# A straight-line pipeline of 128 tiles written as a loop of eight-step bodies on every engine

**Profiler page.** One profiled execution on the slowest core, in us unless ns is written; L12 is line 12 of the kernel. 1 busy time (PEld: TensorE's weight loads), 2 busy tenths in 40 slices (PEclk: granted clock), 3 DMA queues, 4 the chain that ended last, 5 costly groups with the idle time before them and its releaser, 6 DMA issues.

```text
span 3254.1 us, 48516 instructions
## 1 busy us (share of the span) xinstructions
PE 3045.3 (94%) x16506; PEld 2465.5 (76%) x16506; DVE 2651.4 (81%) x5644; ACT 2638.6 (81%) x4114; POOL 1827.9 (56%) x2455
## 2 busy tenths in 40 slices
PE   6999999999999999999999999999999999999997
PEld 5777777777777777777777777777777777777776
DVE  4788888888888888887888888888888888888885
ACT  4888888878888888888788888888887888888785
POOL 2655655555565556555555655565555556555653
PEclk9999999999999999999999999999999999999999
DMA  2433433343343334333433433344334334333433
GB/s 86 80 75 68 81 78 69 71 81 76 69 77 77 75 69 81 78 69 72 81 75 69 77 77 74 69 81 78 69 72 81 75 69 77 77 74 69 81 75 67
DMA packets 96201, 244.17 MB, mean 75 GB/s; under 512 B 8659, under 2 KB 46548, under 8 KB 95956
## 3 DMA queue, kind: packets, MB, share of 16 engines
q0 software_dynamic: 53248, 201.34, 34.3%
q1 hardware_dynamic: 42708, 39.73, 4.0%
HBM read 22.94 MB, written 16.78 MB: 12 GB/s over the span
## 4 chain that ended last, share of the span: by engine, by line
PE 74%; issue 11%; DVE 10%; ACT 2%; DMA 1%; POOL 1%; SPq 0%; POOLq 0%; DVEq 0%
PE banks L510 66%; DVE x_out L810 8%; PE banks L559 4%; ACT mix L651 2%; PE banks L583 2%; PE banks L587 2%; PE banks L515 1%; DMA wexp<-wexp 1%; DVE dens L815 1%; DVE rden L821 1%; POOL sums L400 0%; DMA sums<-in_L_ffn_keys_dram 0%; SPq L344 0%; DVE last_down L818 0%; DVE at L806 0%
## 5 line engine op out<-in xcount | busy, mean ns | idle before, releaser
L400 POOL TENSOR_TENSOR sums<-scores 128x1024 f32<-128x1024 f32 x512 | 1076.4, 2217 | 391.4 <-ACT scores L632 391.4
L810 DVE SCALAR_TENSOR_TENSOR x_out<-y_sb,rstd,x_mid 128x256 f32<-128x256 f32 x128 | 562.9, 4398 | 25.5 <-POOL rstd L386 25.5
L510 PEld LDWEIGHTS banks<-xn2T,wupT 128*128 128x128 f32 x4096 | 477.4, 192 | 9.1 <-DVE state L842 2.7
L510 PE MATMUL banks<-deT,xn2T 128*128 128x512 f32 x1024 | 481.5, 593 | 0.0
L510 PE MATMUL banks<-xn2T,wupT 128*128 128x128 f32 x4096 | 478.2, 275 | 1.9 <-DVE state L842 1.9
L510 PE MATMUL banks<-wdownT,hT 128*128 128x256 f32 x2048 | 465.1, 381 | 0.0
L510 PE MATMUL banks<-ue,gT 128*128 128x256 f32 x2048 | 463.0, 380 | 0.0
L386 POOL TENSOR_TENSOR rstd<-var_eps,minus_half 128x1 f32<-128x1 f32 x512 | 284.5, 557 | 309.1 <-ACT mix_sq L658 168.6
L510 PEld LDWEIGHTS banks<-wdownT,hT 128*128 128x128 f32 x2048 | 391.7, 191 | 52.8 <-issue 0.5
L510 PEld LDWEIGHTS banks<-ue,gT 128*128 128x128 f32 x2048 | 390.1, 190 | 52.8 <-issue 0.5
L559 PE MATMUL banks<-v_one,sk_nat 128*128 128x258 f32 x512 | 141.7, 400 | 161.6 <-ACT mix L651 161.6
(11 more groups left out here) (140 smaller groups left out, 7628.1 us busy)
## 6 DMA issues: line engine op xcount, KB each, us to landing
wexp<-wexp POOLq DMA_DIRECT2D x128, 1024.0 KB, 7.9
wexp<-wexp POOLq DMA_DIRECT2D x128, 512.0 KB, 4.6
x_in<-_attn_hidden_states_dram SPq DMA_DIRECT2D x128, 128.0 KB, 2.2
out_dram<-x_out SPq DMA_DIRECT2D x128, 128.0 KB, 1.7
wexp<-in_L_ffn_W_up_dram SPq DMA_DIRECT2D x1, 1024.0 KB, 8.0
prob<-in_L_ffn_down_embed_dram SPq DMA_DIRECT2D x1, 1024.0 KB, 10.5
ue<-in_L_ffn_up_embed_dram SPq DMA_DIRECT2D x1, 1024.0 KB, 12.6
wexp<-in_L_ffn_W_down_dram SPq DMA_DIRECT2D x1, 1024.0 KB, 12.7
```

Of the source, the lines that this page charges most:

```text
L400: return nc.gpsimd.tensor_tensor(sums[:, k, :, :], scores[:, k, 0:XIN].unsqueeze(2).broadcast_to([P, XIN, NKEYS]), scores[:, HEADS + k, :] ...
L510: last = nc.tensor.matmul(out, lhs(c), rhs(c), start=(start and c == 0), stop=(stop and c == chunks - 1))
L810: nc.vector.scalar_tensor_tensor(x_out[:, :], y_sb[:, 0:D], rstd[:, LN_Y, t[7] % 2:t[7] % 2 + 1], x_mid[:, t[7] % SLOTS, :], ALU.mult, ALU ...
```

**Timings so far.**

| what | value |
|---|---|
| median of 3 runs | 3258.09 us (3256.08 to 3258.97) |
| the profiled execution | 3255.82 us, its span 3254.1 us |
| instructions in the span | 48516 |
| PE busy | 3045.3 us, 94% |
| PEld busy | 2465.5 us, 76% |
| DVE busy | 2651.4 us, 81% |
| ACT busy | 2638.6 us, 81% |
| POOL busy | 1827.9 us, 56% |
| chain that ended last, by engine | PE 74%, issue 11%, DVE 10%, ACT 2% |
| granted TensorE clock | 0.996 of full speed |

**Computes.**

```python
x = x + layernorm(attn(layernorm(x)))        # causal linear attention, chunks of 128
x = x + layernorm(ffn(layernorm(x)))         # dense FFN + product-key experts

# attn: per chunk, sq = elu(q)+1, sk = elu(k)+1, carry S_kv (256x256) and z (256)
num = tril(sq @ sk.T) @ v + sq @ S_kv;   den = rowsum(tril(sq @ sk.T)) + sq @ z
local = num / max(den, eps);             S_kv += sk.T @ v;   z += sk.sum(0)
out = (g * (sq @ memory) / max(sq @ memory_norm, eps) + (1 - g) * local) @ w_o.T

# ffn: dense = silu(h @ W_up.T) @ W_down.T     (inner width 1024)
# experts: 4 heads; scores of 2 x 64 keys, the 8 best of their pairwise sums,
#          weight silu((h . down_embed[e]) * softmax(scores)[e]), summed over up_embed[e]  (1024 experts)
```

**Modification.**

`pipeline` now writes the first 16 steps and the last 7 as before, and the 112 steps between them as a loop on each engine: 14 rounds of a body with eight steps. `Tile` stands for a tile number in the loop, the loop's register plus a constant. Taken modulo 2, 4 or 8 it gives a constant, so the buffer addresses are constants; the values of the waits are register expressions, and so are the chunk numbers in the addresses of the two DMAs that touch `hidden` and `out`. Inside the loop the waits under `if not steady` are absent. `alone(eng)` is a semaphore increment of its own that stands between a wait and the instruction behind it; the diff adds it ahead of DMAs, `bn_aggr` and `max`.

```diff
         def wait(eng, s, value, most=None):
-            value = value if most is None else min(value, most)
-            if value > 0:
-                eng.wait_ge(s, value)
+            if not isinstance(value, int):
+                eng.wait_ge(s, value + 0 if isinstance(value, Tile) else value)
+            elif value > 0:
+                eng.wait_ge(s, value if most is None else min(value, most))
...
-        def pipeline(body):
-
-
-            for step in range(TILES + STAGES - 1):
-                body([t if 0 <= t < TILES else None for t in range(step, step - STAGES, -1)],
-                     STAGES + SLOTS <= step < TILES)
+        PERIOD = BATCH
+        FIRST = (STAGES + SLOTS + PERIOD - 1) // PERIOD * PERIOD
+
+        @dataclass(frozen=True)
+        class Tile:
+            loop: object
+            shift: int
+
+            def __add__(self, n):
+                return self.loop + (self.shift + n) if self.shift + n else self.loop + 0
...
+            def __rmul__(self, n):
+                return (self + 0) * n
+
+            def __mod__(self, n):
+                assert PERIOD % n == 0
+                return self.shift % n
+
+            def __floordiv__(self, n):
+                assert n == PERIOD
+                return ((self + 0) >> (PERIOD.bit_length() - 1)) & (CHUNKS - 1)
+
+        def pipeline(eng, body):
+
+
+            def peeled(step):
+                body([t if 0 <= t < TILES else None for t in range(step, step - STAGES, -1)], False)
+
+            for step in range(FIRST):
+                peeled(step)
+            with eng.Fori(FIRST, TILES, PERIOD) as i:
+                for step in range(PERIOD):
+                    body([Tile(i, step - k) for k in range(STAGES)], True)
+            for step in range(TILES, TILES + STAGES - 1):
+                peeled(step)
...
                     sp.wait_ge(s_x_out_ready, t[7] + 1)
+                    alone(sp)
                     sp.dma_start(out_tiles[:, chunk_of(t[7]), seq_of(t[7]), :], x_out[:, :]).then_inc(s_x_stored, 16)
...
                     pool.wait_ge(s_last_expert_added, t[5] + 1)
+                    alone(pool)
                     pool.dma_start(wexp[:, 1::2, :], wexp[:, 0::2, :], accum_op=ALU.add).then_inc(s_head_pairs_summed, 16)
...
                     dve.wait_ge(s_x_mid_stats, t[4] + 1)
+                    alone(dve)
                     nc.vector.bn_aggr(mv[:, LN_M, t[4] % 2, :], stats[:, LN_M, t[4] % 2, :]).then_inc(s_x_mid_moments, 1)
...
                     dve.wait_ge(s_route_scores_ready, t[4] + 1)
+                    alone(dve)
                     for k in range(HEADS):
...
                     dve.wait_ge(s_candidates_ready, t[4] + 1)
+                    alone(dve)
                     for k in range(HEADS):
...
-            pipeline(body)
+            pipeline(dve, body)
```

More of the change, by code:

```diff
@@ L3 @@
 from contextlib import ExitStack
+from dataclasses import dataclass
 import math
@@ L284, in sandwich_kernel, with __sub__ @@
         STAGES = 8
-        def pipeline(body):
-            for step in range(TILES + STAGES - 1):
-                body([t if 0 <= t < TILES else None for t in range(step, step - STAGES, -1)],
-                     STAGES + SLOTS <= step < TILES)
+        PERIOD = BATCH
[6 more added lines that the diff above has]
+                return self.loop + (self.shift + n) if self.shift + n else self.loop + 0
+            def __sub__(self, n):
+                return self + (-n)
+            def __rmul__(self, n):
[16 more added lines that the diff above has]
+                peeled(step)
         def seq_of(t):
@@ L358, in body @@
                         wait(sp, s_x_mid_ready, t[0] - 3)
+                        alone(sp)
+                    alone(sp)
                     sp.dma_start(x_in[:, t[0] % SLOTS, :], x_tiles[:, chunk_of(t[0]), seq_of(t[0]), :]).then_inc(s_x_loaded, 16)
-            pipeline(body)
+            pipeline(sp, body)
             sp.wait_ge(s_x_stored, 16 * TILES)
@@ L454, in body @@
                     power(LN_O, t[3] % 2).then_inc(s_mix_rstd, 1)
-            pipeline(body)
+            pipeline(pool, body)
         @block.tensor
@@ L600, in body @@
                     last.then_inc(s_qk_in_psum, 1)
-            pipeline(body)
+            pipeline(pe, body)
         @block.scalar
@@ L701, in body @@
                     nc.scalar.activation(wexp[:, 1, :], prob[:, 1, :], ACT.Silu).then_inc(s_head_1_weights_ready, 1)
-            pipeline(body)
+            pipeline(act, body)
         @block.vector
```

**Outcome.** Change in run time: +0.84%.

| | before | after |
|---|---|---|
| median | 3258.30 us (3256.08 to 3258.97, 4 runs) | 3286.27 us (3281.34 to 3287.87, 4 runs) |
| profiled execution | 3255.82 us, span 3254.1 us | 3287.75 us, span 3286.0 us |
| PE busy | 3045.3 us | 3052.9 us |
| granted TensorE clock | 0.996 | 0.994 |

The kernel is slower: ratio 1.0084, interval 1.0067 to 1.0102, or 28 us.

What follows compares the result with a forecast made beforehand. The prediction took bare TensorE work to bound most of the step and the hand-over circle the rest. It added 22 us for register waits and 18 us for jumps to 3258, giving 3298 us, eight times in ten between 3200 and 3370.

Steps and rivals of the forecast that it cites:

- TensorE sets most of the step: In the 24.84 us steady step, TensorE was taken as busy nearly throughout, its bare work setting most of the time.
- the circle through `x_out`, `dens`, `rden` and `mix`: Hand-over chain back to TensorE, said to set the rest of the step; TensorE waits about 1.3 us a step for `mix`.
- The two rows read as equally long: Profile rows ahead of `dens`: `x_out` on VectorE, 4.46 us, was taken to last just as long as GpSimd's last two `sums`.
- Register arithmetic costs 0.05 us at each of four hand-overs: Register waits count only at four hand-overs on the circle: 0.2 us a step, 22 us over 112 looped steps.
- A jump costs 2 us, two thirds of it visible: At 13 jumps to the loop's head, instructions are fetched anew; TensorE's queued work hides part, so 18 us show.
- The 1.2 us read from the queue's row: Time per instruction fetch, taken from 132 fetches at 0.3% of 16 engines' span; with start-up, 2 us a jump.
- Strongest way to the other side: GpSimd's `sums` delayed, `x_out` ahead at 0.4 us, TensorE's pause gone: 146 us saved, about 3150 us; chance of faster 0.25.

**Why the sum came out near but its steps did not.**

The main cause of the 28 us is that TensorE's loop body of eight steps is not kept near the engine. At each of the 13 jumps back its first instructions are fetched anew, and TensorE stands still for 1.4 to 2.05 us, 22.8 us in all. With TensorE alone put back to straight-line code the kernel took 3259.14 us (ratio 1.0008 to before), with TensorE alone looped 3285.93 us (1.0087), and with a loop body of four steps on every engine, 27 jumps and four of the eight sequences left out 3259.15 us (1.0006), its TensorE instruction queue moving 21 packets in place of 155.

The Trainium skill, page "Runtime: NRT & Kernel Launch", section "Instruction fetch mechanics", says that a taken branch to instructions outside those at hand forces a DMA fetch before execution goes on; the thirteen pauses agree, 1.75 us each. The page gives TensorE room for 2,048 instructions. An estimate by it: eight steps of 128 matmuls and 128 weight loads are 2,048 before any wait is counted, just too many, and four steps 1,024. The two traces agree with that: eight steps of the looped kernel show 2,125 TensorE instructions, waits and register work included, and are fetched anew, while four steps, 1,065, are not. No run here searched for the limit. The page also speaks of two fetched pages of 256 instructions as the window; four steps fill four such pages and were still not fetched again, and there the measurement decides.

Point by point:

- *TensorE sets most of the step, the circle through `x_out`, `dens`, `rden` and `mix` the rest.* This fits: an ordinary step took 24.85 us after and 24.84 before, with the same 1.3 us wait for `mix`. No run changed the circle itself. The two rows read as equally long, `x_out` and the two `sums` beside it, are 4.46 and 4.17 us.
- *Register arithmetic costs 0.05 us at each of four hand-overs, 22 us in all.* This step failed. With every engine looped but only one round, so that all register waits stayed and no jump was left, the kernel took 3260.69 us (1.0009, interval 1.0000 to 1.0019) and its ordinary step 24.84 us. The unchanged step says that the arithmetic is over before the wait that ends last; how the engine arranges it no run shows. The argument that most of it is hidden was in the prediction; that the four hand-overs are exempt from it was not supported by a row.
- *A jump costs 2 us, two thirds of it visible, 18 us in all (13 x 2 x 2/3 is 17.3).* Right mechanism, term too small: the thirteen steps with a jump are 28.6 us too long, 2.2 us each. From the start of the fetch to the next matmul 2.5 to 3.05 us pass, not 2, and queued matmuls cover 0.4 to 1.1 us of that. The visible share was right, 1.75 of 2.77 us on average. The pauses are 22.8 us; 2.2 us more are the usual overlap of 0.17 us that the first matmul behind each pause lacks. The 1.2 us read from the queue's row is only the packet's own time (0.9 to 1.5 us at the jumps, 1.2 on average); 1.6 us more pass before the engine runs.
- *Left out: the clock.* It is the remaining 3.4 us. After two of the thirteen pauses (2.05 and 1.93 us) TensorE ran 3.4 us at half clock, 1.7 us lost each time.
- *Strongest way to the other side: GpSimd's `sums` come late, `x_out` runs ahead of them and takes 0.4 us.* It did not happen; `x_out` took 4.40 us on average before and after. The short time itself is real: in the traces before and after, the last three of its 128 runs, with no `sums` beside them, took 0.48 us.

So 40 us were forecast and 28 measured, out of one term that is nearly zero and one that was about two thirds of its size. The two errors had opposite signs, and that brought the sum near; this was luck. The range of 3200 to 3370 us was so wide that either error alone would have stayed inside it, at about 3276 or 3309 us, so the range bears out neither term.

**What to carry to other kernels.**

Here the loop cost nothing measurable once the body was short enough for every engine to keep it, and what counted was TensorE, which sets the step: it has 256 matmuls and weight loads in each. Look at the instruction queues' packets, which fell to almost nothing (21 and 20) when the bodies were kept. Packets alone are no loss: with TensorE straight and the others looped their queue moved 90, at no measurable cost. Fewer, longer rounds do not help by themselves: doubling the body halved TensorE's pauses, but GpSimd began to pause, and the kernel stayed at 3282.49 us. Where the body ends matters too: with TensorE's body begun and ended at its wait for `mix`, the same 13 jumps cost 44.8 us in place of 28.6, because no queued matmuls covered the fetch and half clock followed more often. To end a body where the engine has much queued work is what this suggests; other places were not tried.

**What the runs showed of the hardware.**

- TensorE's instruction queue (q8) moves packets of 16,384 bytes, the other queue, but for a few small ones, packets of 8,192. In the change, a refetch at a jump shows as one q8 packet that starts 0.4 to 1.1 us ahead of the pause and a second 3.1 to 3.6 us after the first.
- A wait against a register value costs nothing measurable in a step: 24.84 us with registers, 24.84 us with constants.
- The granted clock can fall behind a single pause. It fell behind 2 of the change's 13 pauses (1.4 to 2.05 us) and, with the body ended at the wait for `mix`, behind 10 of 13 that lasted 2.9 to 3.4 us. One of the change's, 2.04 us at 2155.43 us, was not followed by a fall, so the pause's length alone does not tell it.
- No refetch of the other four engines reaches the step's length at eight steps a body: with TensorE straight and these four looped, their queue moved 90 packets, and the steps with a jump were as long as the others, 24.84 us. With 16 steps a body GpSimd paused 2.6 to 2.9 us at each jump, and TensorE waited 8.4 us in all for the DMA behind it.
- GpSimd pauses 0.39 us at the start of a round even where the window from 1200 to 1600 us shows no instruction packet (body of four steps).
- VectorE's `x_out` takes 4.47 us beside GpSimd's `sums` and 0.48 us without them.
